# Two-layer cross attention and six local-attention layers: loops with registers written out as straight code

## The chip, the core and the metric

The kernel runs on one core of a Trainium2 chip. A core has five engines with an instruction stream each: TensorE (PE, matrix multiply), VectorE (DVE), ScalarE (ACT), GpSimd (POOL) and SyncE (SP, which here only starts DMAs). They meet through semaphores: an instruction can add to one, and an instruction can wait until one has reached a value. The metric is the device time of one execution in microseconds, the median of several; lower is better.

## What is computed

The input is two sequences of 1024 tokens with 256 features, and a context of 77 rows for each. Four parts follow one another, each after a layer norm and each added to its input:

```
x = x + cross_attention_0(norm(x), ctx)            # 16 heads of 16
x = x + ternary_ffn(norm(x))                       # weights rounded to -1, 0, 1; inputs to 8 bits; inner 1024
x = x + cross_attention_1(norm(x), ctx, ctx)       # 16 heads of 16, causal mask, output projection
x = x + local_stack(norm(x))                       # the part below
```

The local stack has six layers. Each is

```
for i in range(6):
    x = attn(shift(x), Wqkv[i], q_scale[i], k_scale[i], Wo[i]) + x   # 16 heads of 64, window 64 and the one before
    x = ffn(shift(x), g[i], b[i], W1[i], b1[i], W2[i], b2[i]) + x    # norm, 256 -> 2*682, gelu gate, 682 -> 256
```

where `shift` moves half of the features down by one token, and queries and keys are normalised to length one and turned by rotary tables before the scores.

## The kernel before

The token rows lie in SBUF in one tensor `stream`, as 8 tiles of 128 tokens for each of the two sequences. An item is one tile of one sequence, so there are 16 items; they go through every part alternately, sequence 0 and sequence 1.

The first three parts (`cross_attention`, `bit_feed_forward`, `cross_attention` again) are software pipelines: every engine has a list of stages, each with a lead in items, and `pipeline` (line 172) issues, step after step, the stages of the items that stand at those leads. In some engines this is already straight code (`straight=True`: VectorE and ScalarE in the first two parts, TensorE in the first). In the others the steps in which all stages are active stand in a hardware loop of two steps (`engine.Fori`, line 185), and the values that semaphores are waited for, and the addresses of tiles, come out of registers (`engine.snap`).

The local stack (`local_layers`, line 951) takes most of the time. Each engine has its own program for a layer, `run_layer`. It stands in a loop over the first five layers and in a second loop of one turn for the last (`with pe.Fori(0, depth - 1) as layer`, line 2145 for TensorE, 1645 VectorE, 1862 ScalarE, 1406 GpSimd, 1279 SyncE). Within a layer there are two stages:

- Attention (`attention`, line 1153): 16 items. On VectorE and ScalarE a loop of three turns (line 1169) holds four items; on TensorE the items are written out (`straight=True`), but the wait values are still registers, computed from the layer number. One item on TensorE is projections of the next item with fp32 split in two parts (lines 1881 to 1883), transposes (1897), scores (1938, 1939), values (1954, 1956), the output projection (1903 to 1905). VectorE reduces the scores to their maxima (1466), subtracts them (1469), sums squares (1455) and applies the rotary tables (1429, 1431, 1440); ScalarE does exponentials (1719) and copies out of PSUM (1724 and others); GpSimd finishes norms and rotation (1309 to 1327); SyncE loads the shifted rows `xs` by three DMAs per item (1186, 1188, 1190).
- Feed forward (`feed_forward`, line 1141): 8 tiles, both sequences at once. The first and the last tile are written out, the six between are a loop (line 1147) on four engines and a loop of its own (line 1274) on SyncE. TensorE multiplies by W2 (2133 to 2135) and then by W1 for the next tile (1998 to 2000). Between these the next tile's normalised rows are transposed (2007), scaled and copied by ScalarE (1820, 1828) and split by VectorE (1586).

The order of the work on each engine is the order of the program text; nothing plans it. The start of a layer on TensorE is one transpose of a second item's rows (line 1874, from `start`, line 1969), which waits for the first item's rows to be split, and then the first query projection.

Of the kernel before, what the change touches and what calls it, by code (L numbers as in the profile page):

```python
# [30 lines left out]
SEQS = 2  # L31
# [4 lines left out]
DMA = 16  # L36
# [125 lines left out]
class Item:  # L162


    def __init__(self, index, first_tile=0, before=None):
        self.index, self.seq, tile = index, index % SEQS, index // SEQS
        self.t = first_tile + tile
        self.before, self.this = before[tile:tile + 2] if before else (self.t + 1, self.t + 2)
        self.last_seq, self.last = 1 - self.seq, (self.this if self.seq else self.before)


def pipeline(engine, *stages, straight=False):
# [15 lines left out]
    for number in range(-high, first_full):  # L188
        step(number, Item)
# [5 lines left out]
    for number in range(first_full + 2 * full_pairs, count - low):  # L195
        step(number, Item)
# [59 lines left out]
def cross_attention(nc, stream, ident, early, tensors, score_scale, project, name, context, wqkv_raw=None, kept=None, ternary=None,  # L256
# [15 lines left out]
    with counters, ctx:  # L272
# [81 lines left out]
        def _(pool):  # L354
# [32 lines left out]
            if project:  # L387
                start_counts(pool, last_rstd_step, counts=2)
                start_counts(pool, biased)
                pipeline(pool, (3, first_norm), (-1, last_norm), (2, add_bias), (2, split_piece))  # L390
            else:
                pipeline(pool, (3, first_norm))

        @block.vector
        def _(dve):
# [110 lines left out]
            pipeline(dve, *stages, straight=bool(ternary))  # L506

        @block.scalar
        def _(act):
# [71 lines left out]
            pipeline(act, *stages, straight=bool(ternary))  # L581
# [5 lines left out]
        def _(pe):  # L587
# [94 lines left out]
            def total_sizes(item):  # L682
                if ternary and item.index == SUMMED:
# [3 lines left out]
            pipeline(pe, (0, lambda item: turn_probs(0, item)), (-1, turn_mix), (1, scores), (2, turn_xn),  # L687
                     (0, lambda item: turn_probs(1, item)), (-1, turn_o), (2, queries), (0, values), (-1, output),
                     (0, total_sizes), straight=bool(ternary))
# [3 lines left out]
def bit_feed_forward(nc, stream, ident, early, ternary, attn_w, second, context):  # L693
# [19 lines left out]
    with counters, ctx:  # L713
# [49 lines left out]
        def _(pool):  # L763
# [20 lines left out]
            pipeline(pool, (0, lambda item: dequantise(1, item)), (3, first_norm),  # L784
# [166 lines left out]
def local_layers(nc, stream, ident, early, attn_w, ffn_w, rope_tables, depth, kept, out):  # L951
# [12 lines left out]
    with counters, ctx:  # L964
# [188 lines left out]
        def attention(engine, layer_tiles, start, step, straight=False):  # L1153
# [11 lines left out]
            if straight:  # L1165
                for two in range(TILES // 2 - 1):
                    tiles_of(two)
# [1158 lines left out]
```

## Time and profile before

| | |
|---|---|
| time of the runs | 3234.02 us, median of 3 (3232.86 to 3235.08) |
| the profiled execution, its own time | 3228.87 us |
| its span, first to last instruction | 3226.8 us |
| mean granted TensorE clock | 0.984 of full |
| TensorE matmul busy | 3009.9 us (93% of the span) |
| TensorE weight load busy | 2620.7 us (81%) |
| VectorE busy | 2230.0 us (69%) |
| ScalarE busy | 1727.6 us (54%) |
| GpSimd busy | 1311.8 us (41%) |
| instructions in all | 80357, of them 62060 matmuls and weight loads |

Busy times count work alone: arithmetic on registers, branches, waits and the issue of DMAs are not in them. Instructions of an engine's sequencer (the part that fetches, waits and hands work to the engine) are marked with a q behind the engine's name, as PEldq. A row of the timeline has the start, the duration, the engine, the line of the kernel, the operation and its tiles; in brackets the idle time of the engine before it and what ended it. "issue" there means that nothing the profile shows ended it.

### The profile page before, as it was taken

The page shows a single profiled execution, that of the slowest core. Times are in us where ns is not written, and L with a number is a line of the kernel's source. Part 1 is how long each engine was busy: PE and PEld are TensorE (multiplying, and loading weights), DVE is VectorE, ACT ScalarE, POOL GpSimd, SP SyncE. Part 2 cuts the span into 40 slices and gives each one's busy share as a digit, 9 for nine tenths or more (in the row PEclk, how much of TensorE's full clock was granted, in tenths as well). Part 3 has the DMA queues.
Part 4 walks back from the last instruction along what each step waited for, and adds up shares of the span by engine and source line. Part 5 has one row for each costly group of instructions (what it writes and reads, how often), then busy time and mean ns, then how long its engine had stood idle before and what let it go on. Part 6 is the DMA issues. An engine that isn't in the chain of part 4 may idle for free.

```text
span 3226.8 us, 80357 instructions
## 1 busy us (share of the span) xinstructions
PE 3009.9 (93%) x31026; PEld 2620.7 (81%) x31034; DVE 2230.0 (69%) x3496; ACT 1727.6 (54%) x2729; POOL 1311.8 (41%) x1675
## 2 busy tenths in 40 slices
PE   7868969999989999999999999999899999999999
PEld 6646758888978888978888888879788889788889
DVE  6685657776577776577775677775677765677765
ACT  4565535555555555555555455555555555555554
POOL 1022344444244453344543345452454442454530
PEclk9998989999999999999999999999999999999999
DMA  3100010001110001200002200011100011100011
GB/s 133 40 1 7 17 48 21 21 20 54 48 49 21 20 21 59 70 21 20 20 16 68 66 20 21 18 39 56 58 21 18 21 50 48 53 19 21 21 34 49
DMA packets 85792, 115.11 MB, mean 36 GB/s; under 512 B 13036, under 2 KB 70906, under 8 KB 82170
## 3 DMA queue, kind: packets, MB, share of 16 engines
q1 hardware_dynamic: 72570, 67.98, 7.0%
q10 hardware_dynamic: 12928, 42.91, 5.2%
q8 instruction: 221, 3.62, 0.5%
q14 instruction: 73, 0.60, 0.1%
HBM read 55.93 MB, written 4.19 MB: 19 GB/s over the span
## 4 chain that ended last, share of the span: by engine, by line
PE 52%; DVE 17%; issue 7%; ACT 6%; POOL 2%; DMA 2%; SPq 1%; DVEq 0%; ACTq 0%; POOLq 0%
PE pair L1897 11%; DVE top L1466 7%; DVE sums L1455 4%; DVE probs L1469 3%; PE pair L1998 3%; PE pair L2000 3%; PE pair L1999 3%; PE pair L1954 3%; ACT probs L1719 3%; PE pair L1881 3%; PE pair L1883 3%; PE pair L1882 3%; PE pair L1938 3%; PE small L1905 3%; PE small L1903 3%
## 5 line engine op out<-in xcount | busy, mean ns | idle before, releaser
L1320 POOL TENSOR_TENSOR rot<-rot,sin_part 128x1024 f32<-128x1024 f32 x186 | 443.2, 2383 | 451.7 <-DVE rot L1440 451.4
L1719 ACT ACTIVATE probs<-probs 128x1024 f32<-128x1024 f32 x192 | 203.3, 1059 | 334.6 <-DVE probs L1469 334.6
L1327 POOL TENSOR_TENSOR rot<-rot,inverse 128x1024 f32<-128x1024 f32 x192 | 365.7, 1905 | 20.9
L1998 PE MATMUL pair<-x_hi,w_hi 128*114 128x256 f32 (+1 forms) x1152 | 329.4, 286 | 8.9 <-DVE x_lo L1586 8.7
L2000 PE MATMUL pair<-x_hi,w_lo 128*114 128x256 f32 (+1 forms) x1152 | 324.7, 282 | 0.0
L1999 PE MATMUL pair<-x_lo,w_hi 128*114 128x256 f32 (+1 forms) x1152 | 323.7, 281 | 0.0
L1881 PE MATMUL pair<-wqkv_hi,x_hi 128*128 128x512 f32 x768 | 321.1, 418 | 0.0
L1883 PE MATMUL pair<-wqkv_hi,x_lo 128*128 128x512 f32 x768 | 303.6, 395 | 0.0
L1882 PE MATMUL pair<-wqkv_lo,x_hi 128*128 128x512 f32 x768 | 301.7, 393 | 0.0
L1670 ACT ACTIVATE work<-pair 128x1024 f32<-128x1024 f32 x186 | 189.1, 1016 | 164.8 <-PE pair L1883 164.7
L1466 DVE TENSOR_REDUCE top<-pair 128x8 f32<-128x1024 f32 x192 | 234.1, 1219 | 52.2 <-PE pair L1939 47.6
L1724 ACT ACTIVATE probsT<-pair 128x1024 f32<-128x1024 f32 x192 | 196.4, 1023 | 124.2 <-PE pair L1897 124.2
L1309 POOL TENSOR_TENSOR newton<-inverse 128x16 f32<-128x16 f32 x192 | 41.2, 215 | 531.1 <-ACT inverse L1681 531.1
L1954 PEld LDWEIGHTS pair<-V,probsT 128*64 128x64 f32 x3072 | 193.9, 138 | 74.4 <-issue 54.2
L1954 PE MATMUL pair<-V,probsT 128*64 128x65 f32 x3072 | 218.1, 224 | 24.7 <-ACT probsT L1724 24.7
L1469 DVE TENSOR_TENSOR probs<-pair,top 128x1024 f32<-128x1024 f32 x192 | 235.1, 1224 | 8.6
L1897 PE MATMUL pair<-ident,rot 128*128 128x128 f32 x1536 | 206.4, 278 | 32.1 <-DVE rot L1440 16.8
L1429 DVE TENSOR_TENSOR sin_part<-pair,layer_tables 128x512 f32<-128x512 f32 x192 | 131.6, 686 | 151.0 <-ACT work L1670 151.0
L1440 DVE TENSOR_TENSOR rot<-pair,layer_tables 128x1024 f32<-128x1024 f32 x192 | 233.8, 1218 | 0.0
L1844 ACT ACTIVATE work<-pair,fw 114x256 f32<-114x256 f32 (+1 forms) x288 | 132.9, 469 | 188.4 <-PE pair L2000 188.3
L1897 PE MATMUL pair<-ident,probs 128*128 128x128 f32 x1536 | 205.2, 277 | 27.5 <-ACT probs L1719 22.5
L1903 PE MATMUL small<-wo_hi,oT_hi 128*128 128x256 f32 x768 | 229.4, 299 | 0.0
(250 smaller groups left out, 9076.3 us busy)
## 6 DMA issues: line engine op xcount, KB each, us to landing
V<-V ACTq DMA_DIRECT2D x96, 260.0 KB, 2.9
probs<-in_attn_w SPq DMA_DIRECT2D x40, 384.0 KB, 3.2
fw<-in_ffn_w ACTq DMA_DIRECT2D x6, 2140.0 KB, 8.9
xs<-stream SPq DMA_DIRECT2D x192, 64.0 KB
xs<-stream SPq DMA_DIRECT2D x192, 63.5 KB
attn_rest<-in_attn_w SPq DMA_DIRECT2D x6, 1152.0 KB, 5.3
layer_tables<-in_rope SPq DMA_DIRECT2D x6, 1024.0 KB, 5.8
bit_raw<-in_bit_w SPq DMA_DIRECT2D x3, 1024.0 KB, 6.8
```

The costliest lines, as they stand in the source:

```text
L1320: pool.tensor_tensor(rot[i][:], rot[i][:], sin_part[i][:], ALU.add).then_inc(rotated[i][seq], 1)
L1327: pool.tensor_tensor(rot[i][:], rot[i][:], inv.to_broadcast([P, HEADS, HD]), ALU.mult)\
L1466: dve.tensor_reduce(top[:, cols], scores, AXIS_X, ALU.max).then_inc(top_ready[half][seq], 1)
L1469: dve.tensor_tensor(probs[:, half], scores, top[:, cols].rearrange("p (h o) -> p h o", o=1) .to_broadcast([P, HALF, P]), ALU.subtract).the ...
L1881: mm(out, hi[:, c, :], w_hi[:, c, :], start=(c == 0), stop=False)
L1882: mm(out, hi[:, c, :], w_lo[:, c, :], start=False, stop=False)
L1883: final = mm(out, lo[:, c, :], w_hi[:, c, :], start=False, stop=(c == KC - 1))
L1897: final = tr(pairs[g][:, c // 4, (c % 4) * P:(c % 4 + 1) * P], rows[:, c * P:(c + 1) * P], ident[:])
L1954: mm(out[0:WINDOW, :], probsT[half][:, at, 0:WINDOW], V[seq][1 - b][:, head, :], start=True, stop=True)
L1998: mm(out, w1_hi[:, c, at:at + n], x_hi[:, c, :, :], start=(c == 0), stop=False)
L1999: mm(out, w1_hi[:, c, at:at + n], x_lo[:, c, :, :], start=False, stop=False)
L2000: last = mm(out, w1_lo[:, c, at:at + n], x_hi[:, c, :, :], start=False, stop=(c == KC - 1))
```

## The change

`Fori` is gone everywhere. `pipeline` walks all steps in Python, the five `run_layer` programs are called six times with a Python number for the layer, and the inner loops of attention, feed forward and SyncE's loads are Python loops. `snap` is gone, so that each value waited for and each tile address is a number in the instruction. The order of the work on each engine, its tiles, its semaphores and the values waited for stay as they are. One branch in GpSimd's `step` is rewritten for the same effect (`if not isinstance(t, int)` to `if t`), and VectorE's `step` forms `kept_before` in all layers though only the last uses it.

```
-def pipeline(engine, *stages, straight=False):
+def pipeline(*stages):
     count = SEQS * TILES
     low, high = min(ahead for ahead, _ in stages), max(ahead for ahead, _ in stages)
-    def step(number, item_of):
+    for number in range(-high, count - low):
         for ahead, stage in stages:
             if 0 <= number + ahead < count:
-                stage(item_of(number + ahead))
-    if straight:
-        for number in range(-high, count - low):
-            step(number, Item)
-        return
-    first_full, full_pairs = -low, (count - high + low) // 2
...
-    with engine.Fori(0, full_pairs) as n:
-        tiles = (high - low + 1) // 2 + 1
-        before = [engine.snap(n + 1 + tile) for tile in range(tiles + 1)]
-        for number in range(first_full, first_full + 2):
-            step(number, lambda index: Item(index, n, before))
...
+                stage(Item(number + ahead))
@@ feed_forward
-            with engine.Fori(1, TILES - 1) as t:
-                before = engine.snap(layer_tiles + t)
-                step(t, before, engine.snap(before + 1), engine.snap(before + 2))
+            for t in range(1, TILES - 1):
+                before = layer_tiles + t
+                step(t, before, before + 1, before + 2)
@@ attention
-            if straight:
-                for two in range(TILES // 2 - 1):
-                    tiles_of(two)
-            else:
-                with engine.Fori(0, TILES // 2 - 1) as two:
-                    tiles_of(two)
+            for two in range(TILES // 2 - 1):
+                tiles_of(two)
@@ SyncE, and the same in its other loop
-                    with sp.Fori(0, TILES // 2) as two:
-                        load_rows(two)
+                for two in range(TILES // 2):
+                    load_rows(two)
@@ one of many waits and values (TensorE)
-                    chunks_done, split_w2 = pe.snap(this * 2), pe.snap(layer * 2 + 2)
+                    chunks_done, split_w2 = (this * 2), (layer * 2 + 2)
@@ the layer loop, the same on all five engines
-            with pe.Fori(0, depth - 1) as layer:
-                run_layer(layer, False)
-            with pe.Fori(depth - 1, depth) as layer:
-                run_layer(layer, True)
+            for layer in range(depth):
+                run_layer(layer, layer == depth - 1)
```

## Rows read from the trace of the kernel before

**Rows 1.** The page's first line.

```profile
span 3226.8 us, 80357 instructions
```

**Rows 2.** Stretches of attention and feed forward: length, busy of PE, PEld, DVE, ACT, POOL.

```profile
1000.00:1200.00 200.00, 196.24 (x2267) 167.93 (x2267) 150.06 (x199) 108.53 (x162) 97.36 (x114) 1.00 0.09 20
1275.00:1355.00 80.00, 78.52 (x654) 76.86 (x653) 46.09 (x102) 43.40 (x90) 23.81 (x30) 1.00 0.17 47
```

**Rows 3.** Who waited for whom on PE: us in total, times, longest.

```profile
PE pair L1897 <- ACT probs L1719: 22.5, 51, 1.8
...
PE pair L1998 <- DVE x_lo L1586: 8.7, 28, 0.7
PE small L1874 <- issue: 7.5, 4, 2.1
```

**Rows 4.** Instructions of line 2145: duration ns min/median/max, first and last start.

```profile
L2145 PEldq COMPARE_BRANCH  x5: 78/3484/3854, 891.2 to 2757.9; - x5
```

**Rows 5.** Timeline of PE where a layer begins, three of the five places.

```profile
894.99 0.32 PE L1874 MATMUL small<-ident,xs 128*128 128x128 f32 x1 [1.65 <-issue]
...
1827.69 0.68 PE L1874 MATMUL small<-ident,xs 128*128 128x128 f32 x2 [2.05 <-issue]
...
2759.96 0.38 PE L1874 MATMUL small<-ident,xs 128*128 128x128 f32 x2
```

**Rows 6.** Stretches behind two of these; the number behind POOL is the clock.

```profile
1827.50:1830.90 3.40, 3.21 (x9) 2.64 (x10) 1.73 (x2) 0.38 (x1) 0.00 (x0) 0.50 0.83 323
1361.50:1364.90 3.40, 3.40 (x16) 2.82 (x17) 1.43 (x2) 0.63 (x2) 0.00 (x0) 1.00 0.87 355
```

**Rows 7.** Timeline of DVE, first and last score maximum of layers 2 and 6.

```profile
917.08 1.22 DVE L1466 TENSOR_REDUCE top<-pair 128x8 f32<-128x1024 f32 x1 [4.37 <-PE pair L1939]
...
1239.80 1.21 DVE L1466 TENSOR_REDUCE top<-pair 128x8 f32<-128x1024 f32 x1
...
2783.01 1.23 DVE L1466 TENSOR_REDUCE top<-pair 128x8 f32<-128x1024 f32 x1 [5.41 <-PE pair L1939]
...
3104.66 1.21 DVE L1466 TENSOR_REDUCE top<-pair 128x8 f32<-128x1024 f32 x1
```

**Rows 8.** Register arithmetic of line 2043 on PE's sequencer, as in rows 4.

```profile
L2043 PEldq ALU_OP  x40: 32/32/36, 455.4 to 2619.0; - x40
```

**Rows 9.** Instructions of line 1468 on DVE's sequencer.

```profile
L1468 DVEq ALU_OP  x23: 40/40/45, 494.8 to 2995.4; - x23
```

**Rows 10.** Timeline of DVE through one item's scores.

```profile
958.96 1.23 DVE L1466 TENSOR_REDUCE top<-pair 128x8 f32<-128x1024 f32 x1 [0.29 <-PE pair L1939]
960.32 1.22 DVE L1469 TENSOR_TENSOR probs<-pair,top 128x1024 f32<-128x1024 f32 x1
...
963.24 1.21 DVE L1466 TENSOR_REDUCE top<-pair 128x8 f32<-128x1024 f32 x1
964.48 1.23 DVE L1469 TENSOR_TENSOR probs<-pair,top 128x1024 f32<-128x1024 f32 x1
```

**Rows 11.** Instructions of line 1827 on ACT's sequencer.

```profile
L1827 ACTq ALU_OP  x36: 38/38/38, 810.7 to 3207.0; - x36
```

**Rows 12.** Timeline of ACT at that line, in one feed-forward tile.

```profile
1302.85 0.80 ACT L1820 ACTIVATE probs<-small,fw 128x128 f32<-128x128 f32 x2
1303.76 0.63 ACT L1828 ACTIVATE x_hi<-probs 128x512 fp32r<-128x512 f32 x1
```

**Rows 13.** Timeline of PE where the next tile begins.

```profile
1318.72 0.37 PE L1998 MATMUL pair<-x_hi,w_hi 128*114 128x256 f32 x1 [0.16 <-DVE x_lo L1586]
```

**Rows 14.** Instructions of line 1147, the feed-forward loop, on PE's sequencer.

```profile
L1147 PEldq COMPARE_BRANCH  x36: 83/215/228, 818.9 to 3215.2; - x36
```

**Rows 15.** Instruction queue in the DMA view: attention (1000 to 1086), whole span.

```profile
q8 instruction: 8, 0.13, 0.6%
...
q8 instruction: 221, 3.62, 0.5%
```

**Rows 16.** The DMA view of feed forward (803 to 889), its only queue.

```profile
q1 hardware_dynamic: 4355, 3.87, 16.2%
```

More of the change, by code:

```diff
@@ L1130, in items @@
         def items(engine, layer_tiles, two, tiles):
-            first = engine.snap(layer_tiles + two * 2)
-            count = [first] + [engine.snap(first + n) for n in range(1, tiles + 1)]
+            first = (layer_tiles + two * 2)
+            count = [first] + [(first + n) for n in range(1, tiles + 1)]
             return [AttentionItem(seq, two * 2 + b, count[b], count[b + 1], b % 2)
@@ L1193, in run_layer @@
             def run_layer(layer, final):
[L1194 removed]
+                layer_tiles = (layer * TILES + 1)
                 def load_rows(two):
[L1196 to L1197 removed]
+                    first = (layer_tiles + two * 2)
+                    count = [first, (first + 1), (first + 2)]
                     for b in range(2):
                         before, this = count[b], count[b + 1]
[L1200 removed]
+                        t, tile = two * 2 + b, two * 2 + b + 1
                         for seq in range(SEQS):
@@ L1404, in run_layer @@
                 feed_forward(pool, layer_tiles, start, step)
-            with pool.Fori(0, depth - 1) as layer:
-                run_layer(layer, False)
-            with pool.Fori(depth - 1, depth) as layer:
-                run_layer(layer, True)
+            for layer in range(depth):
+                run_layer(layer, layer == depth - 1)
         @block.vector
@@ L1643, in run_layer @@
                 feed_forward(dve, layer_tiles, start, step)
-            with dve.Fori(0, depth - 1) as layer:
-                run_layer(layer, False)
-            with dve.Fori(depth - 1, depth) as layer:
-                run_layer(layer, True)
+            for layer in range(depth):
+                run_layer(layer, layer == depth - 1)
         @block.scalar
@@ L1860, in run_layer @@
                 feed_forward(act, layer_tiles, start, step)
-            with act.Fori(0, depth - 1) as layer:
-                run_layer(layer, False)
-            with act.Fori(depth - 1, depth) as layer:
-                run_layer(layer, True)
+            for layer in range(depth):
+                run_layer(layer, layer == depth - 1)
         @block.tensor
@@ L1920, in scores @@
                 view = scores_view(1 + half)
-                tile = 0 if isinstance(item.t, int) and item.t == 0 else 1
+                tile = 0 if item.t == 0 else 1
                 for odd in range(2):
@@ L2028, in step @@
                     if second:
-                        loads = pe.snap((second.before + layer_tiles - 1) * LOAD)
+                        loads = ((second.before + layer_tiles - 1) * LOAD)
                         pe.wait_ge(attn_added[seq], item.before)
@@ L2106, in last_step @@
                         hidden_chunk(f, chunks_before)
-                attention(pe, layer_tiles, start, step, straight=True)
+                attention(pe, layer_tiles, start, step)
                 def start(before, this):
```

134 lines of the change are left out of this document (59 added, 75 removed).

## The prediction

> **What bounds the kernel now.** I read the page's totals first, then stretches of the two stages that repeat, then the waits of TensorE, and then the timeline wherever TensorE stops. In attention TensorE is busy for 196.24 of 200 us, in feed forward for 78.52 of 80 [rows 2]; the next engine, VectorE, is at 150.06 and 46.09. So TensorE's own work sets the time, and nothing that merely makes another engine's program shorter helps, unless TensorE waits for just that. What can be won in the repeating stages is bounded: 3.76 us per 200 and 1.48 per 80 is all the idle time there, some 2% of the span. The largest waits in it are for ScalarE's exponentials (22.5 us in 51 waits), which themselves wait for VectorE's score maxima and subtraction, and for VectorE's `x_lo` (8.7 us in 28) [rows 3]. A third entry is of another kind: the transpose of line 1874, 4 times, 7.5 us in all, for no releaser ("issue") [rows 3]. No semaphore ended this idle time, so it is the sequencer that had nothing to hand over. It is the first instruction of a layer.
>
> **The change part by part.** The profile holds 80357 instructions [rows 1], some 70,000 of them work, so a few thousand are register arithmetic, moves and branches that go. They cost 30 to 70 ns each in their own engine's sequencer and count only where work waits behind them.
>
> *The jump back at the end of a layer on TensorE.* It stands in the trace five times: four taken, median 3484 ns and longest 3854, and one not taken, 78 ns, where the loop ends before the last layer [rows 4]. The sequencer is ahead of the matmuls when it reaches the jump, so only the last part is bare: 1.65 us before the second layer, 2.05 before the fourth [rows 5], 7.5 us in the four [rows 3]. Where the jump isn't taken the same transpose follows without any idle time [rows 5], so its rows and the split it waits for are there: nothing else is late in this place. I take all of it, 7.5 us. Below it could be 3, if the time comes back at the next wait of the layer's start (the first keys' rotation, on VectorE and GpSimd, shifts with the projections, so I expect little). Above it there is the clock. Behind the jump at 1825 us TensorE had 0.50 of its full clock for 3.4 us, which is 1.2 of 2.4 GHz, after 2.05 us of idleness; behind the one at 1359 us, after as long a pause, it kept 1.00 [rows 6]. Without the pause such a half-clock stretch has no cause, and 3.4 us at half the clock hold 1.7 us of work: up to 9.2.
>
> The Trainium skill says of this ("Runtime: NRT & Kernel Launch", section "Instruction fetch mechanics") that a taken branch whose target isn't among the pages held forces a fetch of the target before execution goes on, and that such fetches are a reason for full unrolling. By that rule, the trace agrees: 3484 ns for taken, 78 for not taken [rows 4].
>
> *The inner loops on TensorE.* The 36 branches of the feed-forward loop take 215 ns in the sequencer [rows 14], but TensorE is at 98% through them [rows 2] and its timeline has no idle time at them, so the queue of matmuls covers them. I take 0. If that cover were gone it would be 36 x 0.2 = 7 us, against me before and for me after.
>
> *Register arithmetic on TensorE in attention.* The items are straight code already; only sums for wait values go, for example line 2043, 40 times, the last at 2619.0 us [rows 8]. That last time says something: in the last layer these instructions are absent, presumably because a loop of one turn leaves nothing to compute, and SyncE's loop is written out there too. So the last layer is a trial of the change within the trace. From its first to its last score maximum it takes 3104.66 - 2783.01 = 321.65 us, the second layer 1239.80 - 917.08 = 322.72 [rows 7]. That is 1.07 for a layer; the work is the same. As it is one pair of rows I take 1.0, for five layers 5.0 us. Bounds: 0 (if the difference has another cause) and 10.6 (if VectorE, ScalarE and GpSimd, which keep registers even in the last layer, give as much again).
>
> *VectorE's maximum to subtraction.* In most items line 1469 starts 1.24 us behind 1466, in some 1.36 (958.96 to 960.32) [rows 10]; there one addition on a register (line 1468) sits between them and is itself what waits for the maximum. It occurs 23 times [rows 9]. VectorE, ScalarE's exponentials and TensorE's transposes form the chain that TensorE waits for, so each tenth of a microsecond arrives: 23 x 0.1 = 2.2 us rounded down; 0 to 2.8.
>
> *ScalarE between scaling and copying.* In feed forward, line 1828 starts at 1303.76, when 1820 ended at 1303.65 [rows 12]: 0.11 us with a register addition (line 1827, 36 times) [rows 11], where about 0.03 would be left. It is on the way to `x_lo`, for which TensorE's next tile waits 0.16 us [rows 13], though not in every tile. 36 x 0.08 = 2.9 us is the upper end, 0 the lower; I take half, 1.5, since about every second tile shows the wait.
>
> *The rest*: the loops of the three pipelines, SyncE's additions ahead of each DMA (hidden by loads that come a whole item early), GpSimd's loops (it idles most of the time) and the branches of VectorE and ScalarE (tens of ns, before waits). I take 0.5 us, from 0 to 3: the nearest price is the 0.1 of rows 10, for some 30 steps in those loops.
>
> No part adds a wait or work, and the order stays. What is added is program text: 5 further copies of each layer on each engine, and on TensorE 5 further copies of the feed-forward tile. What that may cost is the first rival.
>
> Sum: 7.5 + 5.0 + 2.2 + 1.5 + 0.5 = 16.7 us. The profiled execution took 3228.87 us (span 3226.8 and 2.07 around it): 3212.2. The median of the runs lies 5.15 us above it (3234.02), so **3217.3 us**, 0.5% faster. With all lower ends the gain is 3 (3231), with all upper ends 9.2 + 10.6 + 2.8 + 2.9 + 3 = 28.5 (3205.5).
>
> **The rivals.**
>
> *Instruction fetch in straight feed-forward code: slower.* TensorE gets its instructions by a DMA queue, 221 packets and 3.62 MB, about 16 KB each. In 86 us of attention it took 8 packets [rows 15]; in 86 us of the feed-forward loop the instruction queue does not appear at all [rows 16], so the loop ran from what was already held. Written out, 5 of 6 turns in 6 layers, 30 tiles, must be fetched, roughly a packet each. If each were as late as the fetch behind the layer's jump, 7.5 / 4 = 1.9 us, that is +56 us: 3217 + 56 = 3273. It decides from the point where 9 of the 30 stall. Against it: in attention 8 such fetches in 86 us leave TensorE at 98%, with more instructions per microsecond than in feed forward (4534 in 200 us against 1307 in 80 [rows 2]). For it only that feed forward was never run this way. The same page of the Trainium skill calls the crossing of such a boundary in sequence mostly hidden; by that this rival is 0. Chance 0.07.
>
> *Nothing is won.* The jump's time returns at the wait for the first keys' rotation, the last layer's 1.07 us is due to its missing weight loads, and waits of VectorE and ScalarE were hidden: a gain of 0 to 6, 3228 to 3234, say 3231. For it: TensorE is at 98% anyway [rows 2]. Against it: rows 5 show a pause that vanishes with the jump. Chance 0.13.
>
> *More is won.* VectorE and ScalarE give in attention as much as TensorE did, and half-clock stretches go: a gain of 24 to 28, say 3208. The 22.5 us of waits for the exponentials [rows 3] leave room for it; rows 9 to 12, the only additions that I find between a release and its work, speak against. Chance 0.12.
>
> **How the numbers follow.** The forecast (a gain of 10 to 22 us, 3212 to 3224) has 0.68. Less than 0.2%, 6.5 us, can't be told from no change. Faster by more: 0.68 + 0.12 and a little of the second rival, 0.82. Within: 0.11. Slower: 0.07. The range runs from all upper ends to the middle of the second rival, 3205 to 3230, and leaves out the fetch rival and the slow half of the second.
>
> **What would show it.** No branch in the trace; no idle time by "issue" before line 1874 at the four layer starts, and full clock behind them; every layer from first to last maximum at or under 321.7 us; 1469 always 1.24 us behind 1466; 1828 right behind 1820. The prediction is wrong if TensorE in feed forward falls under 98% with idle time by "issue" at regular distances (fetch), or if the waits at the layer's start grow by what the jump gave back.

## The result, and the profile after

The changed kernel takes 3202.63 us (median of 4 runs, 3199.31 to 3203.08) against 3233.44 for the kernel before (4 runs, 3228.87 to 3235.08): a ratio of 0.9905, 95% interval 0.9888 to 0.9922. Measured again beside some of the experiments it was 0.9910 (0.9897 to 0.9924). It is faster by 1%, about twice what the forecast gave (3217.3), and lies below the range given (3205 to 3230). The profiled execution took 3202.50 us, its span is 26.1 us shorter than before.

The first line of the page after, and its groups of busy time:

```profile
span 3200.7 us, 76767 instructions
PE 3005.9 (94%) x31026; PEld 2626.8 (82%) x31034; DVE 2217.3 (69%) x3496; ACT 1727.0 (54%) x2729; POOL 1312.0 (41%) x1675
```

The work is the same (PE busy 3009.9 before, 3005.9 now); there are 3590 instructions fewer, none of them work. The line numbers have shifted: 1874 is now 1840, 1881 is 1847, 1897 is 1863, 1998 is 1964, 2133 is 2099, 1466 is 1436, 1469 is 1439, 1719 is 1687, 1586 is 1556, 1820 and 1828 are 1788 and 1796.

Who waited for whom on TensorE after, in the form of [rows 3]:

```profile
PE pair L1920 <- ACT probsT L1692: 23.8, 89, 1.1
PE pair L1863 <- ACT probs L1687: 11.4, 7, 1.8
PE pair L1964 <- DVE x_lo L1556: 4.5, 11, 0.4
```

The idle time by issue before the first transpose of a layer, 7.5 us in [rows 3], has no row any more. The wait for `x_lo` fell from 8.7 us in 28 places to 4.5 in 11. The row of the exponentials (22.5 us in 51 places before, 11.4 in 7 after) can't be compared like that: these rows leave out each idle time under 0.15 us, and many waits fell just below it. The groups of lines have all idle time of TensorE behind the bar, however short, and only then the part over 0.15 us. Before and after:

```profile
L1897 PE MATMUL pair<-ident,probs 128*128 128x128 f32 x1536 | 205.2, 277 | 27.5 <-ACT probs L1719 22.5
...
L1863 PE MATMUL pair<-ident,probs 128*128 128x128 f32 x1536 | 204.6, 276 | 20.7 <-ACT probs L1687 11.4
L1920 PE MATMUL pair<-V,probsT 128*64 128x65 f32 x3072 | 218.8, 225 | 23.9 <-ACT probsT L1692 23.8
```

So the wait for the exponentials fell by 6.8 us (27.5 to 20.7).

Two stretches like those of [rows 2], attention and feed forward, then three of 3.4 us (behind the wait for the first rotated keys of a layer, behind the last score maximum of a layer, and the first projections of a layer); columns as in [rows 2] and [rows 6]:

```profile
1000.00:1200.00 200.00, 196.82 (x2256) 169.48 (x2255) 149.96 (x203) 110.00 (x164) 96.59 (x118) 1.00 0.09 20
1262.00:1342.00 80.00, 79.51 (x668) 78.42 (x666) 46.18 (x107) 43.36 (x90) 19.55 (x29) 1.00 0.17 47
...
1368.30:1371.70 3.40, 2.94 (x11) 2.06 (x10) 2.05 (x3) 1.33 (x2) 3.27 (x3) 0.51 0.38 78
1235.10:1238.50 3.40, 3.36 (x22) 3.12 (x24) 3.22 (x6) 1.65 (x2) 2.25 (x3) 0.51 0.44 126
1352.80:1356.20 3.40, 3.40 (x18) 2.83 (x17) 3.25 (x4) 2.03 (x4) 0.00 (x0) 1.00 0.79 229
```

In feed forward TensorE's idle time fell from 1.48 to 0.49 us per 80, in attention from 3.76 to 3.18 per 200. The clock is full where the jump was, but half (1.2 of 2.4 GHz) in two other places of each layer.

The timeline of TensorE after: where two neighbouring feed-forward tiles begin, and where a layer begins (answering [rows 13] and [rows 5]):

```profile
1299.59 0.38 PE L1964 MATMUL pair<-x_hi,w_hi 128*114 128x256 f32 x1
...
1312.91 0.38 PE L1964 MATMUL pair<-x_hi,w_hi 128*114 128x256 f32 x1
...
1352.57 0.28 PE L2101 MATMUL small<-w_hi,hidden_lo 114*128 114x256 f32 x1
1352.69 0.38 PE L1840 MATMUL small<-ident,xs 128*128 128x128 f32 x2
1352.83 0.48 PE L1847 MATMUL pair<-wqkv_hi,x_hi 128*128 128x512 f32 x1
```

A tile takes 13.32 us (1312.91 - 1299.59). In the kernel before it is 1318.72 of [rows 13] less the beginning of the tile before it, 13.47:

```profile
1305.25 0.37 PE L1998 MATMUL pair<-x_hi,w_hi 128*114 128x256 f32 x1
```

The transpose of the new layer follows its predecessor without idle time.

And of VectorE, first and last maximum of layer 2, and the item of [rows 10]:

```profile
914.31 1.23 DVE L1436 TENSOR_REDUCE top<-pair 128x8 f32<-128x1024 f32 x1 [4.51 <-PE pair L1905]
...
1235.00 1.21 DVE L1436 TENSOR_REDUCE top<-pair 128x8 f32<-128x1024 f32 x1
...
955.90 1.23 DVE L1436 TENSOR_REDUCE top<-pair 128x8 f32<-128x1024 f32 x1 [0.26 <-PE pair L1905]
957.15 1.22 DVE L1439 TENSOR_TENSOR probs<-pair,top 128x1024 f32<-128x1024 f32 x1
```

From first to last maximum it is 320.69 us (322.72 in [rows 7]), and the subtraction stands 1.25 behind the maximum.

**Where the 26.1 us of span went.** I cut each trace at four events of each layer (first and last score maximum, first and last matmul by W2) and summed each stretch over the layers. In us:

| kernel | up to the first maximum | attention, first to last maximum, 6 layers | last maximum to first W2 matmul, 6 | feed forward, 6 | last W2 matmul to next first maximum, 5 | tile period in the loop |
|---|---|---|---|---|---|---|
| before | 451.7 | 1934.7 | 113.5 | 599.5 | 122.2 | 13.47 |
| after | +1.7 | -10.4 | +2.8 | -8.0 | -12.5 | 13.32 |
| TensorE alone | -1.2 | -2.9 | +0.1 | -2.6 | -10.6 | 13.39 |
| ScalarE alone | -0.6 | -0.3 | +0.8 | -3.6 | +1.1 | 13.39 |
| VectorE alone | +0.4 | -5.3 | -1.2 | -0.2 | +5.2 | 13.47 |
| GpSimd, SyncE alone | -1.1 | +1.7 | +0.9 | -1.4 | +4.5 | 13.47 |
| all but TensorE | +0.6 | -5.7 | +1.6 | -4.5 | +1.5 | 13.39 |

The last five rows are experiments below. Their layer boundary (fifth column) is uneven as long as TensorE's jump is there: 122 to 128 us in the traces with that jump in its usual place, depending on how often a half-clock stretch of 3.4 us follows it, and 109 to 112 where TensorE's program is written out whole. The profile of the kernel before has one of the shortest, with such a stretch behind two of its four jumps; the others with the jump have it behind one to four.

### The profile page after: what moved, and what is told of

The parts are those of the page before. It is cut to its first block, busy times and chain, and to the rows that moved or that the text cites. A ratio compares the mean times of both kernels' runs of the same rounds, so it can differ in the third digit from the quotient of the medians.

```text
span 3200.7 us, 76767 instructions
## 1 busy us (share of the span) xinstructions
PE 3005.9 (94%) x31026; PEld 2626.8 (82%) x31034; DVE 2217.3 (69%) x3496; ACT 1727.0 (54%) x2729; POOL 1312.0 (41%) x1675
## 4 chain that ended last, share of the span: by engine, by line
PE 57%; DVE 16%; issue 6%; ACT 5%; POOL 1%; SPq 1%; DMA 1%; DVEq 0%; ACTq 0%; POOLq 0%
PE pair L1863 11%; DVE top L1436 6%; PE pair L1964 4%; PE pair L1966 4%; PE pair L1965 4%; DVE sums L1425 4%; DVE probs L1439 3%; PE pair L1920 3%; PE pair L1847 3%; PE pair L1849 3%; PE pair L1848 3%; ACT probs L1687 3%; PE pair L1904 3%; PE small L1871 3%; PE small L1869 3%
## 5 line engine op out<-in xcount | busy, mean ns | idle before, releaser
L1687 ACT ACTIVATE probs<-probs 128x1024 f32<-128x1024 f32 x192 | 203.3, 1059 | 322.4 <-DVE probs L1439 322.3
L1920 PE MATMUL pair<-V,probsT 128*64 128x65 f32 x3072 | 218.8, 225 | 23.9 <-ACT probsT L1692 23.8
L1425 DVE TENSOR_REDUCE sums<-work 128x16 f32<-128x1024 f32 x186 | 224.7, 1208 | 0.0
```

Source lines behind the costliest of these rows:

```text
L1425: dve.tensor_reduce(s, squares, AXIS_X, ALU.add).then_inc(summed[i][seq], 1)
L1920: mm(out[0:WINDOW, :], probsT[half][:, at, 0:WINDOW], V[seq][1 - b][:, head, :], start=True, stop=True)
```

## The experiments

Each kernel is the one before, or the changed one where it says so, with one thing different. Times are medians; ratios are to the kernel before on the same chip. In the kernels in which loops of some engines are written out, each loop stands as `for t in turns(pe, "pe", ...)`, which is a Python range for the engines named and `Fori` for the rest, so that line numbers stay and branches carry line 2339.

### One engine at a time

```
+LAYERS, IN_LAYER = ("pe",), ("pe",)      # or "act"; "dve"; "pool" and "sp"
-            with pe.Fori(0, depth - 1) as layer:
+            for layer in turns(pe, "pe", 0, depth - 1, LAYERS):
-            with engine.Fori(1, TILES - 1) as t:
+            for t in turns(engine, name, 1, TILES - 1, IN_LAYER):
```

> Only TensorE's program of the local stack is written out (its layer loop and its feed-forward loop); the other four engines and the three pipelines keep their loops. The forecast, by its own terms: the jump back 7.5 us and the register arithmetic in attention 5.0, so 12.5 us under the kernel before; the period of a feed-forward tile stays 13.47 us, because the forecast gave TensorE's inner loop nothing. Theory of the carried wait, formed from the trace after: in the feed-forward loop the wait for x_lo is taken by a register addition (line 1993, 36 times, 89 ns from its start to that of the matmul), so writing out TensorE alone shortens the period to 13.38 to 13.39 us and gives 3 us more, 15 to 16 us in all. Rival, that the parts do not add up because the gain needs all engines: under 9 us.

> Only ScalarE's program of the local stack is written out. The forecast: 1.5 us, from line 1827, which it took to matter in every second tile. Theory of the carried wait: line 1827 takes the wait for the scaled rows in all 36 tiles and x_lo is waited for in each, so the period of a feed-forward tile falls from 13.47 to 13.38 or 13.39 us and the gain is 3 us, a little more if the last tile and the layer's start profit as well. Rival, that all of the feed-forward gain of the full change (13.47 to 13.32) is ScalarE's: the period is 13.32 here and unchanged with TensorE alone.

> Only VectorE's program of the local stack is written out. The forecast: 2.2 us, from line 1468 in attention, 0.4 us per layer from first to last score maximum (322.6 to 322.2). Theory of the carried wait: the same 2 us from line 1468; other additions of VectorE that take a wait (lines 1523, 1521, 1627) stand before sums that TensorE does not wait for, so nothing in feed forward (13.47 stays). Rival, that VectorE's loops are what ScalarE's exponentials waited for: 5 us or more and 321.7 per layer.

> Only GpSimd's and SyncE's programs of the local stack are written out. Forecast and theory of the carried wait alike: within 1 us of the kernel before, since GpSimd idles most of the time and the loads come an item early. Rival, that the rest of the layer boundary (2.5 us per layer gained by the full change where the jump explains 1.9) is GpSimd's first rotation or SyncE's loads: 2 to 4 us faster, with a shorter wait before line 1897 at the start of a layer.

Measured: TensorE alone 3216.38 us, ratio 0.9953 (0.9939 to 0.9966), 15.1 us faster than the 3231.47 beside it; ScalarE 0.9986 (0.9977 to 0.9995), 4.5 us; VectorE 0.9981 (0.9972 to 0.9990), 5.8 us; GpSimd and SyncE 1.0002 (0.9992 to 1.0011), nothing. The intervals are wide beside these sizes, so the stretches of the table say more. The same matmul of two neighbouring tiles, TensorE alone:

```profile
1301.00 0.38 PE L1998 MATMUL pair<-x_hi,w_hi 128*114 128x256 f32 x1
...
1314.39 0.37 PE L1998 MATMUL pair<-x_hi,w_hi 128*114 128x256 f32 x1
```

And ScalarE alone:

```profile
1305.04 0.37 PE L1998 MATMUL pair<-x_hi,w_hi 128*114 128x256 f32 x1
...
1318.43 0.37 PE L1998 MATMUL pair<-x_hi,w_hi 128*114 128x256 f32 x1
```

Both are 13.39 us apart: each engine holds one half of the 0.15, as the theory of the carried wait had it, and in every tile. The theory of the carried wait says that an instruction of the sequencer, here an addition, can take the wait that is meant for the work behind it. It is seen in the kernel before. The late wait of a feed-forward tile is TensorE's for `x_lo`. Behind it in the program stands a second wait, for `gated[0]`, whose value is a sum in a register; the instruction that forms the sum comes between the two waits, and the first wait is put on it. Line 1993 in the kernel before, instructions on the sequencer:

```profile
L1993 PEldq ALU_OP  x36: 36/36/36, 812.2 to 3208.5; - x36
L1993 PEldq EVENT_SEMAPHORE  x24: 51/51/51, 774.5 to 3125.7; - x24
```

It occurs 36 times, like line 1827 [rows 11]. In the tiles with it TensorE's matmul starts 0.13 to 0.14 us behind the end of `x_lo`; in the first tile of a layer, where none is, and in all tiles with TensorE written out, 0.05 to 0.06. VectorE's part is 0.9 us per layer of attention. GpSimd and SyncE give 0.5 us in the last tile of each of five layers (13.77 to 13.25 in the traces), and the boundary behind it took it back.

### TensorE's two loops apart, and the other four engines together

```
+LAYERS, IN_LAYER = ("pe",), ()                                              # pe_layers
+LAYERS, IN_LAYER = ("sp", "pool", "dve", "act"), ("sp", "pool", "dve", "act")   # rest4
```

> Only TensorE's layer loop is written out; its feed-forward loop stays, with registers, as do all other engines. Theory: no pause by issue at the layer boundary (as with TensorE's program written out entirely, which gained 15.1 us) and attention at 322.0 us per layer, but a tile period of 13.47 again, since the addition of line 1993 remains in the loop: 15.1 less 30 x 0.08 = 2.4, 12.7 us faster. Rival, that the inner loop's branches matter by themselves: only 8 to 10 us faster.

> All engines but TensorE written out in the local stack; TensorE and the pipelines keep their loops. If the parts add up: 4.5 (ScalarE) + 6 (VectorE) + 0 (GpSimd, SyncE) = 10.5 us faster, tile period 13.39, boundary with the pause by issue of 7.5 to 8.5 us in all. If writing out the others makes the pause longer (with VectorE alone the half-clock stretches behind it were 4 instead of 2): 6 to 8 us faster, boundary up to 26.8 us per layer. If TensorE's part is worth more once the others are fast, the same: the full change gained 31 us, the single parts 26 in sum.

Measured: with the layer loop alone 3220.64 us, 0.9965 (0.9951 to 0.9978), 10.4 faster; the tile period is 13.47 again and attention 322.0 per layer, as the theory had them. It gained 2.3 us less than the 12.7 expected; the boundary is 115.0 us, where TensorE's whole program gives 111.6, and why is not shown. All but TensorE: 3219.42, 0.9957 (0.9943 to 0.9971), 11.6 faster, and the parts add up: 4.5 + 5.8 + 0.8 = 11.1. TensorE alone and the four others together make 15.1 + 11.6 = 26.7, the full change 29.0 to 30.8. From there to the full change attention falls from 1929.0 to 1924.3, so TensorE's register arithmetic is worth 4.7 us in it once the others are straight, and 2.9 alone.

### The loops kept, the two late waits freed

First the order of the two waits was exchanged, on TensorE (where the wait inside `hidden_chunk` is left out for that chunk, as it now stands ahead) and on ScalarE; then also on VectorE at line 1468:

```
-                        pe.wait_ge(xnT_split, following)
+                        pe.wait_ge(gated[FORDER[0] // 2], chunks_done)
+                        pe.wait_ge(xnT_split, following)
...
-                    act.wait_ge(xnT_scaled, this)
                     act.wait_ge(hidden_ready[1], before * 2)
+                    act.wait_ge(xnT_scaled, this)
...
-                dve.wait_ge(top_ready[half][seq], item.this)
                 dve.wait_ge(probsT_ready[half][1 - seq], last)
+                dve.wait_ge(top_ready[half][seq], item.this)
```

> The kernel before with all its loops and registers; only the order of two waits is exchanged in two places of the feed-forward tile: TensorE waits for gated[0] ahead of the wait for x_lo, and ScalarE for hidden_ready[1] ahead of the wait for its own scaled rows, so that the register additions of lines 1993 and 1827 no longer stand between the late wait and its work. Theory of the carried wait: the tile period of the loop falls from 13.47 to 13.32 us, as in the full change, in 30 to 36 tiles, and the kernel is 4.5 to 6 us faster. Rival, that the loop itself (branch, refetch) costs the 0.15 us: 13.47 stays and nothing is won.

> As swap_ff, and on VectorE the wait for probsT is put ahead of the wait for the maxima, so that the addition of line 1468 no longer follows the maximum. With VectorE alone written out the stretch from first to last maximum fell from 322.6 to 321.7 us per layer. By the forecast's price (23 places, 0.1 us) this exchange gives 0.4 us per layer, 322.2, and 2 us more than swap_ff. If line 1468 is the whole of VectorE's part, 321.7 and 4.5 us more. If it is none of it, 322.6.

Both expectations failed. The first measured 0.9999 (0.9989 to 1.0008), with a period of 13.43 us, in the loop and in the first tile too, which had been 13.31. The second was slower, 1.0021 (1.0012 to 1.0030). The reason is a thing that I had overlooked: the work instruction takes only one of the waits ahead of it, the one written first, and the others become separate wait instructions. The exchange put the late wait on such a one, which in the first kernel is (line 2140 is now the wait for `x_lo`)

```profile
L2140 PEldq EVENT_SEMAPHORE  x42: 51/51/51, 797.9 to 3213.3; - x42
```

and from the end of `x_lo` to the matmul it is 0.14 to 0.15 us, no better than behind the addition. VectorE shows the price of one in attention. Groups of lines, the last column being the idle time of VectorE before them in all 192 places, with all three exchanged:

```profile
L1469 DVE TENSOR_TENSOR probs<-pair,top 128x1024 f32<-128x1024 f32 x192 | 235.2, 1225 | 20.0
```

It was 8.6 us in the kernel before. Of these 11.4 us, 9.9 arrived in attention (1945.4 against 1935.5 us with the first exchange alone).

Then the early waits were moved ahead instead, to places where an earlier wait of the same engine implies them, so that the late wait stands alone:

```
+                        if f == FORDER[-1] and following is not None:
+                            pe.wait_ge(gated[FORDER[0] // 2], chunks_done)
...
                     for seq in range(SEQS):
                         act.wait_ge(xnT_ready[seq], this)
+                    act.wait_ge(hidden_ready[1], before * 2)
...
+                dve.wait_ge(probsT_ready[half][1 - seq], last)      # early_all only
                 dve.tensor_reduce(top[:, cols], scores, AXIS_X, ALU.max)
```

> The kernel before with all loops and registers; two waits that earlier waits of the same engine already imply are moved ahead: TensorE's wait for gated[0] to the last W2 chunk, and ScalarE's for hidden_ready[1] ahead of its four scalings. Nothing then stands between the late wait and its work in the feed-forward tile, neither an addition nor a separate wait instruction. Theory, that it is any separate sequencer instruction behind the late event that costs 0.08 us (with the two waits merely exchanged the period was 13.43 in the loop, and 13.43 also in the first tile, which was 13.31 before): 13.32 us in the loop with every loop in place, 30 x 0.15 = 4.5 us faster. Rival, that the loop itself costs something: 13.4 or more.

> As early_ff, and VectorE's wait for probsT is put ahead of the maximum, so that line 1468 waits for the maximum alone. By the price of rows 10 (0.1 us in 23 places) first to last maximum falls from 322.6 to 322.1 or 322.2 us in the first five layers and stays 321.65 in the last: 2 us more than early_ff. If line 1468 is all that VectorE's program gave when written out alone (321.7): 4.5 us more. If TensorE does not wait for this chain: nothing.

Measured: 0.9986 (0.9977 to 0.9995), 4.4 us faster than the 3230.63 beside it, where 4.5 was expected, and 0.9979 (0.9970 to 0.9988), which can't be told from the first. Two neighbouring tiles of the first:

```profile
1304.39 0.38 PE L1998 MATMUL pair<-x_hi,w_hi 128*114 128x256 f32 x1
...
1317.70 0.37 PE L1998 MATMUL pair<-x_hi,w_hi 128*114 128x256 f32 x1
```

13.31 to 13.32 us, in a loop with its branch and its registers. So in feed forward the loop itself costs TensorE nothing; the whole 0.15 us per tile was two late waits that sat on the wrong instruction. VectorE's line 1468 is another matter. Its lines with that wait moved too (the maximum now stands on line 1467):

```profile
L1469 DVE TENSOR_TENSOR probs<-pair,top 128x1024 f32<-128x1024 f32 x192 | 235.1, 1224 | 6.6
L1467 DVE TENSOR_REDUCE top<-pair 128x8 f32<-128x1024 f32 x192 | 234.2, 1220 | 54.9 <-PE pair L1939 50.4
```

The 2.0 us before 1469 are gone (8.6 to 6.6), as the forecast priced them, but first to last maximum stays 322.5 to 322.7 us in four of the first five layers (323.7 in one). Nothing arrived. The time reappears one step on: before the maxima, where VectorE waits for TensorE's scores, it is idle for 54.9 us, against 52.6 with the first kernel and 52.2 in the kernel before. Without the first maximum of a layer it is 4.4 against 4.0 us in each of the first five layers, while the subtractions gave back 0.36 there. VectorE ends its subtraction earlier and then waits as much longer for the next scores.

### The changed kernel with waits exchanged

```
@@ late_second, on the changed kernel
+                        pe.wait_ge(gated[FORDER[0] // 2], chunks_done)
                         pe.wait_ge(xnT_split, following)
@@ late_first, on the changed kernel
-                    pe.wait_ge(v_mixed[seq], item.before * DMA)
                     pe.wait_ge(probsT_copied[0][seq], this)
+                    pe.wait_ge(v_mixed[seq], item.before * DMA)
...
-                dve.wait_ge(o_ready[0][seq], item.this)
                 dve.wait_ge(o_ready[1][seq], item.this)
+                dve.wait_ge(o_ready[0][seq], item.this)
```

> The changed kernel, straight code and no registers, with the waits for gated[0] and for x_lo exchanged in the feed-forward tile of TensorE, so that the late one, for x_lo, lands on a separate wait instruction. Theory of the separate instruction: the period of the tile rises from 13.32 to about 13.40 us (first tile 13.30 to 13.40 too) though no loop, branch or addition is there, 36 x 0.08 = 3 us slower than the changed kernel, 0.9915 of the kernel before. Rival, that the 13.43 of the exchange in the looped kernel came from registers: 13.32 stays.

> The changed kernel, straight code, with two pairs of waits exchanged: before line 1920 TensorE waits for probsT_copied first and v_mixed second, and VectorE before its reciprocals for o_ready[1] first. In the trace after, the late one of each pair sits on a separate wait instruction (83 times 77 ns on TensorE, 95 times 65 ns on VectorE) because the wait written first is the one on the work itself. Theory of the separate instruction: 0.08 us earlier at line 1920 in 83 places, up to 6.5 us faster than the changed kernel, somewhat less where the next wait absorbs it: 3195 to 3200 us, 0.988 to 0.990 of the kernel before. Rival, that such a wait instruction costs nothing or the next wait (for the exponentials) takes all back: as the changed kernel, 0.9905.

Late second: 3203.69 us, 0.9914 (0.9901 to 0.9928), in which 2 us can't be told apart; but the period is 13.37 us (1301.27 to 1314.64) without a loop, a branch or an addition, and 0.14 to 0.15 us from `x_lo` to the matmul. The mechanism holds; of its 0.09 us, 0.05 arrive, and why the rest does not is not shown. Late first, which makes the exchange in both of TensorE's places before line 1920: 3202.51 us, 0.9909 (0.9896 to 0.9923), no gain. The idle time of TensorE tells why:

```profile
L1920 PE MATMUL pair<-V,probsT 128*64 128x65 f32 x3072 | 220.8, 225 | 16.0 <-ACT probsT L1692 7.4
...
L1863 PE MATMUL pair<-ident,probs 128*128 128x128 f32 x1536 | 204.5, 276 | 28.9 <-ACT probs L1687 28.9
```

Line 1920 waits 7.9 us less than in the changed kernel (23.9 to 16.0), some 0.09 us in each of the 83 places, and line 1863, the next one to wait for ScalarE, 8.2 us more (20.7 to 28.9). The rival was right: the next wait took it all.

### VectorE's addresses and VectorE's wait values

```
+LAYERS, IN_LAYER = (), ("dve",)     # dve_inner: addresses are numbers, wait values stay in registers
+LAYERS, IN_LAYER = ("dve",), ()     # dve_layers: only the layer number is one
```

> Only VectorE's inner loops (attention, feed forward) are written out; its layer loop stays, so the tile addresses are numbers and the values waited for are still registers. In the trace before, line 1429 begins in 54 places with an instruction that forms the address of the sine row and takes the wait for the squares, 137 ns from its start to that of the work; it is gone here. Line 1468 has shown no effect (with its addition out of the way the stretch stayed 322.6 us). Theory, that the address of line 1429 is VectorE's part of attention: from first to last maximum 321.7 to 321.8 us in the first five layers, 320.8 in the last, as with VectorE's whole program written out. Rival, that the values waited for are: 322.5.

> The counterpart: only VectorE's layer loop is written out; its attention loop stays with the address of line 1429 in a register, and with it the instruction that takes the wait. Theory of the address: 322.5 to 322.6 us per layer, 321.65 in the last, no gain in time. Rival, the values waited for: 321.7 to 321.8.

Measured: 0.9986 (0.9976 to 0.9995) and 0.9996 (0.9986 to 1.0005). First to last maximum in the first five layers: 322.3 to 322.6 us with the addresses gone, 322.5 to 323.1 with the layer number gone, 321.6 to 321.8 with both (VectorE alone). Neither theory fits. In its last layer, where the layer number is a number in any case, dve_inner has 320.8, as with VectorE written out: it takes both, addresses and values. Which chain of VectorE's instructions this runs through stays open.

### The pipelines ahead of the local stack

```
+PIPES = ("sp", "pool", "dve", "act", "pe")     # pipes
+PIPES = ("sp", "pool", "dve", "act")           # pipes_rest
+LAYERS, IN_LAYER, PIPES = all five, all five, ()   # local_only
```

> Only the three pipelines ahead of the local stack are written out on all engines; the local stack keeps its loops. The forecast gave this part 0.5 us. In the trace after the first row transpose of the local stack stands at 423.69 us against 422.20 before, so here I expect the same: no gain, the local stack beginning at 422 to 424 us, time within 2 us of the kernel before. Rival, that the first part gains and the trace after hid it behind a slow first DMA: 1 to 3 us faster.

> The three pipelines written out on all engines but TensorE, whose instruction stream is then exactly that of the kernel before. With all five written out the kernel was 10 us slower: behind four of the jumps back at the layer end TensorE stopped a second time, 3.9 us ahead of line 1883, by issue, and its next 16 KB of instructions were fetched 7.4 us behind the first ones. Theory of the place: the longer pipelines of TensorE moved the layer loop's start against the 16 KB pieces in which instructions are fetched, and the jump then lands shortly before the end of one; here no such stop, 4 gaps of about 2 us by issue as before, and the time within 3 us of the kernel before. Rival, that other engines' straight pipelines cause it: the stops remain, 3240 to 3246 us.

> The local stack written out on all engines, as in the changed kernel, but the three pipelines with their loops as before. In the five profiles with straight pipelines the first maximum of the local stack stands at 453.4 to 455.3 us, in the ten with looped ones at 450.5 to 454.1, most at 451 to 452. Theory, that the straight pipelines cost 1 to 2 us: 1 to 2 us faster than the changed kernel, 3199 to 3202. Rival, that this is chance of the first DMAs: the same as the changed kernel.

> The changed kernel itself, for a comparison with local_only on the same chip and as a second measurement of its ratio to the kernel before: 0.9905, within 0.9888 to 0.9922.

The straight pipelines alone made the kernel slower by 9.7 us: 3243.31, 1.0030 (1.0019 to 1.0041), which no theory of mine held. Its waits on TensorE:

```profile
PE pair L1883 <- issue: 11.7, 4, 3.9
...
PE small L1874 <- issue: 7.8, 4, 2.2
```

And its timeline behind the first jump:

```profile
899.88 0.43 PE L1874 MATMUL small<-ident,xs 128*128 128x128 f32 x2 [1.86 <-issue]
...
906.74 0.79 PE L1883 MATMUL pair<-wqkv_hi,x_lo 128*128 128x512 f32 x1 [3.90 <-issue]
```

TensorE stops twice behind each jump; the second stops are 3.9, 0.9, 3.9 and 3.0 us long. The times of the fetches say that the second stop is one as well. The instruction queue of that kernel in the DMA view, from 896 to 904 us and from 904 to 906 (packets, MB, share):

```profile
q8 instruction: 1, 0.02, 0.9%
...
q8 instruction: 1, 0.02, 2.9%
```

After the packet of the jump's target, at 896.8, the next comes only at 904.3, when TensorE has been idle since 902.84 (906.74 - 3.90). In the kernel before these two are fetched at 892.1 and 898.7, and no second stop follows. With the four other engines' pipelines straight and TensorE's as it was, the ratio is 1.0003 (0.9994 to 1.0013) and the second stop is gone:

```profile
PE small L1874 <- issue: 8.4, 4, 2.3
```

So it is TensorE's own program ahead of the loop that decides. My account of how is argued, not shown: a longer program puts the loop's first instruction elsewhere among the 16 KB pieces, and here the piece ends soon behind the target. It fits these times; I did not read the addresses. Without the straight pipelines (local_only) the kernel takes 3200.86 us, 0.9908 (0.9893 to 0.9923), against 3201.47, 0.9910 (0.9897 to 0.9924), for the changed kernel on the same chip. They can't be told apart; the profile's first maximum is 0.9 us earlier.

## Why the forecast was short

The direction and the mechanism of the two largest terms were right; the sum was too small, and one step was wrong outright: that TensorE's inner loops, and with them the sequencer instructions in the feed-forward tile, cost nothing. It gave 16.7 us; the two profiled executions differ by 26.4, the medians by 30.8. The profile of before that it started from was the fastest of its four runs, that of after stands at its median, which is 4.4 us between the two differences. Term by term:

- **The jump back, 7.5 us (3 to 9.2).** The step was right and its term too small: the five boundaries give 12.5, with TensorE alone 10.6. (The 3484 ns of [rows 4] is the median of all five branches; the four taken ones last 3467 to 3854.) The 7.5 us by issue are gone entirely and did not come back at the rotation of the first keys. Beside them two of the four jumps were followed by a half-clock stretch (1827.5 us, which [rows 6] shows, and 2295.1), 1.7 us each; the prediction speaks of two jumps and counts one stretch, at the upper end only. 7.5 + 3.4 = 10.9, and the boundary without a jump, between layers 5 and 6, gained 1.1 of its own (22.9 to 21.8).
- **The inner loops on TensorE, 0.** The branches do cost nothing (early_ff). But the step read branches alone and passed over line 1993, 36 additions that take the wait for `x_lo` and start the tile 0.08 us late. This part failed.
- **TensorE's register arithmetic in attention, 5.0 us.** Right: 4.7 beside straight engines, 2.9 alone. The last layer as a trial of the change was a good reading: with the four other engines straight it takes 320.7 us where the first five take 321.7, and in the changed kernel all take 320.5 to 321.0.
- **VectorE at line 1468, 2.2 us.** The size of the delay was right (2.0 us) and its effect wrong: none of it arrived; VectorE waited as much longer for the next scores. VectorE's part of attention is real and larger, 5.3 us alone, and lies elsewhere. The sentence "each tenth of a microsecond arrives" is true only of delays that are added (9.9 of 11.4 us) and was false for this one taken away.
- **ScalarE at line 1827, 1.5 us.** The mechanism was right and the term mis-sized. I took half because the wait for `x_lo` is seen in every second tile; but every tile takes 13.47 us, those without the bracket too, and 36 x 0.08 = 2.9 was simply right (-3.6 measured with ScalarE alone). Some of those waits just have no bracket in the trace. Measuring the period of the tiles would have shown it.
- **The rest, 0.5 us.** The straight pipelines bring nothing; the profiles after start the local stack 0.9 to 1.7 us later. GpSimd and SyncE give 0.5 us in the last tile of a layer.

Feed forward is thus the largest gap: 8.0 us where the forecast had 1.5. The two waits at 36 x 0.08 each and 0.5 in five last tiles make 8.3. The boundary adds 5.0. In attention the forecast's 7.2 met 10.4, of which 2.8 went back behind the last maximum: in each of the six layers a half-clock stretch now stands there (the row at 1235.10), where the kernel before had it in two, at some 0.7 us each.

Of the rivals, *more is won* came nearest (24 to 28 us, 3208), and half of its reason holds: VectorE gives in attention as much as TensorE does, ScalarE does not. That half-clock stretches go is wrong: those behind the jump went, but the traces have 9 such stretches of 3.4 us from 445 us to the end of feed forward before and 12 after. *Fetch stalls* in straight feed-forward code did not occur: the instruction queue moves packets there now, and TensorE is busy for 79.51 of 80 us. From 1262 to 1348 us in the DMA view after:

```profile
q8 instruction: 5, 0.08, 0.4%
```

The Trainium skill ("Runtime: NRT & Kernel Launch", section "Instruction fetch mechanics") says that going on into the next block is mostly hidden and that a taken branch out of the held pages stalls; the trace after agrees with the first, with no idle time by issue at these 5 packets, and that of before with the second (1.65 to 2.1 us by issue, [rows 3, 5]). Shortly behind a jump the first did not hold: in the kernel with straight pipelines the next piece in sequence cost up to 3.9 us. *Nothing is won* fell with the 12.5 us of the boundary.

## What to carry to other kernels

On TensorE the loops of this kernel cost what stood between a late event and the work that waited for it, and the jump out of what was held; their branches and additions elsewhere were free, as it had work queued. VectorE's loops cost 0.9 us per layer of attention in a place that no experiment here finds, so this is not a rule for every engine. Before unrolling, look for sequencer instructions that take the late wait, and let that wait be the one on the work itself: move the other waits ahead to where they are already met, or write the late one first (which moved the work here by 0.09 us, but won no time). Check by the period of a stretch that repeats and by all idle time of a line, rather than by rows that leave out the short waits, and expect a freed wait to pay only until the next one that was nearly as late.

## What the hardware showed that I had not expected

- A wait on an instruction of its own delays the matmul behind it as much as an addition does: 0.14 to 0.15 us from the end of `x_lo` to the matmul, 0.13 to 0.14 behind the addition, 0.05 to 0.06 with the wait on the matmul itself.
- The price of a jump back on TensorE depends on TensorE's program ahead of the loop: with longer pipelines a second stop of up to 3.9 us followed each of the four jumps, 11.7 us in all.
- Closing gaps does not remove half-clock stretches. In the changed kernel they stand in the same two places of each layer, behind the 2.8 us wait for the first rotated keys and at the last score maximum, behind waits of 1.8 and 0.4 us. The kernel before has the same 1.8 us wait at the last score maximum in all six layers, and one of 0.4 to 0.7 us behind it in five, yet its clock was halved there in two layers only. Why stays open.
